# Six layers of local attention and feed-forward: other places for feed-forward pieces, values and the attention output's copy in the engines' orders

### What does this kernel compute?

```python
DEPTH, HEADS, DIM_HEAD, WINDOW = 6, 16, 64, 32       # tokens (4, 1024, 128); inner width 1024; hidden width 341

def attn_layer(x, Wqkv, qs, ksc, Wo):
    q, k, v = heads(split(x @ Wqkv, 3))
    q = l2norm(q) * qs
    k = l2norm(k) * ksc
    q = q * cos * scale + rotate_half(q) * sin * scale
    k = k * cos / scale + rotate_half(k) * sin / scale
    out = local_attention(q, k, v)     # windows of 32: a query sees its window and the one before it
    return merge(out) @ Wo

def ffn_layer(x, g, bln, W1, b1, W2, b2):
    xn = layernorm(x) * g + bln
    a, gate = split(xn @ W1 + b1, 2)
    return a * gelu(gate) @ W2 + b2

x = x + layernorm(linear_attention(layernorm(x)))    # the start, 32 heads of 4
y = layernorm(x)
for i in range(DEPTH):
    y = attn_layer(shift_tokens(y), Wqkv[i], q_scale[i], k_scale[i], Wo[i]) + y
    y = ffn_layer(shift_tokens(y), ln_g[i], ln_b[i], W1[i], b1[i], W2[i], b2[i]) + y
out = x + layernorm(y)
```

### Which lines change?

In slots in which gelus are computed (chunk lag 3, ahead of the last slots), VectorE instead of ScalarE copies the attention outputs out of PSUM, ahead of the row minima. VectorE writes the attention's sum `Y` (`write_y`) behind the row minima instead of ahead of them. On TensorE the second pieces of the product with W1 (`up(f, 1)`) go ahead of the projection of queries and keys; the transposes of the normalized rows (`to_features`) go behind the transposes of the probabilities; the values go ahead of the product with Wo in slots where a sum begins, one slot in four, and stay behind it in the others; and the first pieces (`up(f, 0)`) go behind the outputs.

```diff
--- before.py
+++ after.py
@@ -608,6 +608,11 @@
                     dve.wait_ge(*copied(u - (RAW_RING - QUADS)))
                     dve.tensor_copy(raw[:, u % RAW_RING, :], V_PS).then_inc(v_kept, 1)
 
+            def keep_o(n):
+                if (u := unit(n, OT_LAG)) is not None:
+                    dve.wait_ge(o_done, u + 1)
+                    dve.tensor_copy(oT[:, u % O_RING, :], QO_PS[:, 0:2 * P]).then_inc(o_kept, 1)
+
             for n in range(SLOTS):
                 l_now = parts(n)[0]
 
@@ -615,8 +620,8 @@
                     steps[n](1)
                 if n < UNITS + QT_LAG and chunk(n, 4) is None:
                     invert_sums(n)
-                if (u := unit(n, YW_LAG)) is not None and u % QUADS == QUADS - 1 and u < UNITS - 1:
-                    write_y(u)
+                if n < UNITS and chunk(n, 3) is not None:
+                    keep_o(n)
                 if (u := unit(n, MIN_LAG)) is not None:
 
                     l, t, j = parts(u)
@@ -631,6 +636,8 @@
                     last.then_inc(min_done, 1)
                 if n >= UNITS + QT_LAG and chunk(n, 4) is None:
                     invert_sums(n)
+                if (u := unit(n, YW_LAG)) is not None and u % QUADS == QUADS - 1 and u < UNITS - 1:
+                    write_y(u)
                 if n != LAST_NORMAL_SLOT and (f := chunk(n, 1)) is not None:
                     stats(f)
                 if result(n, "stats") == 0:
@@ -833,7 +840,7 @@
             for n in range(SLOTS):
                 if n == 3:
                     keep_input(1)
-                if not squares_first(n):
+                if not squares_first(n) and not (n < UNITS and chunk(n, 3) is not None):
                     keep_o(n)
                 if (f := chunk(n, 3)) is not None:
                     gelu(f, 0)
@@ -996,6 +1003,17 @@
 
 
 
+            def sum_begins(n):
+
+                return unit(n, Y_LAG) is not None and unit(n, Y_LAG) % QUADS == 0
+
+            def values(u, n):
+                l, t, j = parts(u)
+
+                wait(pe, v_kept, u)
+                wait(pe, min_done, through(n, MIN_LAG))
+                project(V_PS, l, t, j, slice(2, 3)).then_inc(v_done, 1)
+
             TURNS = ((0, 0), (1, 1), (0, 1), (1, 0))
 
             def outputs(u, n):
@@ -1016,6 +1034,8 @@
 
 
             for n in range(SLOTS):
+                if n < UNITS and (f := chunk(n, 3)) is not None:
+                    up(f, 1)
                 if (u := unit(n, 0)) is not None:
                     l, t, j = parts(u)
                     if j == 0:
@@ -1029,12 +1049,8 @@
 
                     wait(pe, qsum_done, u)
                     project(QK_PS[:], l, t, j, slice(0, 2)).then_inc(proj_done, 1)
-                if n < UNITS and (f := chunk(n, 3)) is not None:
-                    up(f, 1)
                 if (f := chunk(n, 4)) is not None:
                     down(f)
-                if n < UNITS and (f := chunk(n, 2)) is not None:
-                    to_features(f)
                 if (u := unit(n, PT_LAG)) is not None:
                     pe.wait_ge(probs_done, u + 1)
 
@@ -1043,7 +1059,7 @@
                     last.then_inc(pT_done, 1)
                 if n == UNITS - 1 + O_LAG:
                     outputs(UNITS - 1, n)
-                if n >= UNITS and (f := chunk(n, 2)) is not None:
+                if (f := chunk(n, 2)) is not None:
                     to_features(f)
                 if (u := unit(n, QT_LAG)) is not None:
                     pe.wait_ge(kscale_done, u + 1)
@@ -1058,6 +1074,8 @@
                                             rot[:, u % ROT_RING, 0, 2 * c:2 * c + 2].rearrange("p h d -> p (h d)"),
                                             ident[:])
                     last.then_inc(qkT_done, 1)
+                if unit(n, V_LAG) is not None and sum_begins(n):
+                    values(n - V_LAG, n)
                 if (u := unit(n, Y_LAG)) is not None:
                     l, t, j = parts(u)
                     if unit(n, QT_LAG) is None:
@@ -1075,16 +1093,10 @@
                         up(f, 2)
                     else:
                         up(f, 1)
-                if (u := unit(n, V_LAG)) is not None:
-                    l, t, j = parts(u)
-
-                    wait(pe, v_kept, u)
-                    wait(pe, min_done, through(n, MIN_LAG))
-                    project(V_PS, l, t, j, slice(2, 3)).then_inc(v_done, 1)
+                if unit(n, V_LAG) is not None and not sum_begins(n):
+                    values(n - V_LAG, n)
                 if n < UNITS and (f := chunk(n, 0)) is not None:
                     to_tokens(f)
-                if n < UNITS and (f := chunk(n, 2)) is not None:
-                    up(f, 0)
                 if (u := unit(n, S_LAG)) is not None:
                     l, t, j = parts(u)
                     if n <= O_LAG:
@@ -1108,8 +1120,8 @@
                         to_tokens(f)
                     if (f := chunk(n, 3)) is not None:
                         up(f, 2)
-                    if (f := chunk(n, 2)) is not None:
-                        up(f, 0)
+                if (f := chunk(n, 2)) is not None:
+                    up(f, 0)
                 if n == 2:
 
                     transposes(xn, 1, LOCAL[1], F_PS[1], a_xn2, a_xn2T_ps)
```

### What does the profiler show before the change?

How to read it: one execution, slowest core, us unless ns; L and a number is a source line. 1 busy time by engine, 2 the same in 40 slices (tenths; PEclk the granted TensorE clock), 3 DMA queues, 4 the chain that set the end, 5 groups by cost and what they waited for, 6 DMA issues and landing times.

```text
span 617.2 us, 18389 instructions; the slowest of 8 cores (612.5 to 617.2 us)
## 1 busy us (share of the span) xinstructions
PE 574.4 (93%) x6237; PEld 419.4 (68%) x6237; DVE 532.9 (86%) x2207; ACT 504.3 (82%) x1674; POOL 470.8 (76%) x522
## 2 busy tenths in 40 slices
PE   5747999999999999999999999999999999999993
PEld 5414776777766777766777767777767777777762
DVE  3288999898899898899898899898899898899735
ACT  1316988998998988998988998988988988998972
POOL 1038999698779798779798879798879797889721
PEclk9858999999999999999999999999999999999997
DMA  6801221211333211333321333311233321111100
GB/s 144 258 3 39 77 68 52 64 52 40 89 93 103 69 51 38 90 92 104 72 53 36 85 91 105 75 52 40 79 92 104 74 54 39 41 49 46 42 25 21
DMA packets 60098, 43.21 MB, mean 70 GB/s; under 512 B 16103, under 2 KB 59110, under 8 KB 60006
## 3 DMA queue, kind: packets, MB, share of 16 engines
q1 hardware_dynamic: 60006, 42.05, 25.4%
HBM read 18.10 MB, written 0.33 MB: 30 GB/s over the span
## 4 chain that ended last, share of the span: by engine, by line
DVE 44%; PE 43%; ACT 7%; issue 2%; POOL 2%; DMA 1%; SPq 0%; ACTq 0%; DVEq 0%
PE bank L940 13%; DVE scores L628 7%; DVE rot_memory L587 6%; DVE sumsq L571 6%; PE bank L1011 5%; PE bank L971 4%; PE bank L1069 4%; PE bank L1100 4%; PE bank L1057 4%; DVE rot_memory L585 4%; PE bank L1042 4%; DVE bank L586 4%; DVE rot_memory L592 3%; DVE sumsq L597 3%; PE bank L993 2%
## 5 line engine op out<-in xcount | busy, mean ns | idle before, releaser
L940 PE MATMUL bank<-wqkv,X 128*128 128x512 f32 x480 | 212.5, 525 | 14.9 <-DVE rot_memory L592 8.6
L724 POOL TENSOR_TENSOR rnorm<-sumsq,half_neg 128x8 f32<-128x8 f32 x120 | 197.0, 1642 | 6.8 <-DVE sumsq L597 6.8
L862 ACT ACTIVATE probs<-scores,rowmin 128x96 f32<-128x96 f32 x480 | 173.4, 370 | 0.2
L702 POOL TENSOR_TENSOR probs<-probs,rsum 128x384 f32<-128x384 f32 x120 | 99.1, 826 | 61.3 <-DVE rsum L602 59.8
L628 DVE CUSTOM_DVE_ANT_0 scores<-bank,masks,rnorm 128x96 f32<-128x96 f32 x480 | 121.6, 309 | 3.8 <-PE bank L1100 2.0
L818 ACT ACTIVATE square<-bank 128x512 f32<-128x512 f32 x120 | 71.8, 598 | 58.6 <-PE bank L940 58.6
L940 PEld LDWEIGHTS bank<-wqkv,X 128*128 128x128 f32 x480 | 73.8, 192 | 32.3 <-issue 18.3
L715 POOL TENSOR_TENSOR rot_memory<-rot_memory 128x256 f32<-128x256 f32 x120 | 87.6, 730 | 9.7 <-DVE rot_memory L587 9.7
L862 ACT ACTIVATION_READ_ACCUMULATOR probs<-scores,rowmin 128x1 f32 x480 | 94.3, 197 | 0.0
L1011 PE MATMUL bank<-pT,vs_memory 96*64 96x64 f32 x1920 | 82.2, 228 | 0.7 <-ACT pT L845 0.7
L733 POOL TENSOR_TENSOR rot_memory<-rot_memory,rnorm 128x256 f32<-128x256 f32 x120 | 76.1, 634 | 8.2
(11 more groups left out here) (112 smaller groups left out, 852.8 us busy)
## 6 DMA issues: line engine op xcount, KB each, us to landing
vs_memory<-raw_memory SPq DMA_DIRECT2D x120, 96.0 KB, 2.0
wqkv<-in_Wqkv SPq DMA_DIRECT2D x24, 384.0 KB, 3.8
vs_memory<-raw_memory SPq DMA_DIRECT2D x120, 64.0 KB, 2.0
wo<-in_Wo SPq DMA_DIRECT2D x6, 512.0 KB, 6.9
vs_memory<-raw_memory SPq DMA_DIRECT2D x96, 32.0 KB, 1.9
w<-in_W SPq DMA_DIRECT2D x6, 341.0 KB
w<-in_W SPq DMA_DIRECT2D x6, 128.0 KB
vs_memory<-no_keys SPq DMA_DIRECT2D x24, 32.0 KB, 1.9
```

What stands on the lines that cost most here:

```text
L702: pool.tensor_tensor(probs[:, r], probs[:, r], rsum[:, r, :, None].broadcast_to([P, QH, GK]), ALU.mult).then_inc(probs_done, 1)
L724: pool.tensor_tensor(rnorm[:, u % NORM_RING, :], sumsq[:, r, 1, :], half_neg[:, 0:2 * QH], ALU.pow).then_inc(rnorm_done, 1)
L862: last = act.activation(probs[:, u % PROB_RING, h, :], scores[:, u % SCORE_RING, h, :], ACT.Exp, bias=rowmin[:, u % SCORE_RING, h:h + 1], ...
L940: return pe.matmul(dst, X[:, WIN + t * P:WIN + (t + 1) * P], wqkv[:, l % 2, j, columns].rearrange("p a n -> p (a n)"), start=True, stop=True)
```

### How fast was the old version?

| | before |
|---|---|
| median of 3 runs | 617.58 us (617.16 to 618.02) |
| the profiled execution | 618.94 us, span 617.2 us on its slowest core |
| spans of the 8 cores | 612.5 to 617.2 us |
| TensorE busy | 574.4 us, 93% |
| VectorE busy | 532.9 us, 86% |
| ScalarE busy | 504.3 us, 82% |
| GpSimd busy | 470.8 us, 76% |
| chain that ended last | VectorE 44%, TensorE 43%, ScalarE 7% |

### Did it help?

The edit saved 1.5% of the run time.

| | before | after |
|---|---|---|
| median | 617.72 us (617.16 to 618.02) | 607.99 us (607.57 to 608.85) |
| ratio | | 0.9845, 95% interval 0.9828 to 0.9862 |
| the profiled execution | 618.94 us, span 617.2 us | 608.85 us, span 606.9 us |
| VectorE busy | 532.9 us, 86% | 539.1 us, 89% |
| ScalarE busy | 504.3 us, 82% | 499.3 us, 82% |

A forecast was written before the change was run, and what follows sets the result against it. TensorE was taken to set the pace, busy 515.6 of 524.0 us. 617.6 less 5.5 (transposes) less 1 (row minima) is about 611; with half a microsecond or more given back, 612.0 us, likely between 608.0 and 616.5.

The forecast's parts named there:

- The main cause: TensorE: transposes of normalized rows behind the probabilities' transposes end a lost wait, about 1.0 us a layer, 5.5 us in all.
- The step that failed: Gelu slots: without the outputs' copy (0.39 us) ScalarE's gelus start earlier; VectorE, waiting 1.28 us, has room for 0.41 us.
- VectorE's smaller slack: VectorE: a shorter period shrinks its slack and its lag turns up as other waits; half a microsecond or more given back.
- A step credited wrongly: VectorE: writing the sums after the row minima removes most of TensorE's 1.3 us wait for them, counted as 1 us.
- the W1 pieces cost and give nothing: TensorE: W1 product pieces are moved, not removed; they cost TensorE nothing unless gelu comes late.
- The way to slower: VectorE, 92% busy, becomes the pace with 16 more copies, delaying minima and transposes 0.3 to 0.5 us; about 621 us; slower 0.09.

### Why was the prediction right in its direction and too small in its size?

The kernel became 9.7 us faster, from 617.72 to 607.99 us. The forecast was 612.0 us, 5.6 us less, with a range from 608.0 to 616.5; the time lies at its low edge, a hundredth of a us below it.

**The main cause, foreseen.** TensorE ran its matmuls in the order of its loop, and once per chunk it stood before the transposes of the normalized rows while the probabilities' transposes, next in the order, had their data: the group behind the projection of queries and keys started 1.43 us after it instead of 0.96. With these transposes put behind the probabilities' and nothing else changed, the kernel took 611.59 us, 6.0 us less; with them put back into the changed kernel it took 612.92 us, 4.9 us more than the change. The prediction had 5.5 us for it, worked out from distances between starts, 0.47, 0.42 and an estimated 0.1 us in the three chunks of a layer; in the trace of the kernel with this part alone the slots of transposes and gelus are 6.1 us shorter: 0.51, 0.19 and 0.43 us for the chunks of a layer in the order of their slots. The printed waits alone (3.1 us) would have given half. The 0.19 us, 1.0 us in all, don't hang on the place alone: with the transposes put back into the changed kernel these slots stayed short. The Trainium skill, "TensorE: Matmul & The Clock Gate", section "Step-by-step: what each phase is for", says that only weight loads are pulled ahead and that matmuls keep program order; the trace agrees, since the probabilities' transposes started 1.66 us after the projection when they stood behind the others, and 0.96 us after it, without a wait, when they stood first.

**The step that failed: the copy was priced at nothing.** The prediction said that with the outputs' copy taken off ScalarE the gelus start earlier and VectorE has room for the copy, and then gave no gain for it and half a us or more back for VectorE's smaller slack. Added to the moved transposes, the copy's move alone took the kernel from 611.59 to 608.07 us, 3.5 us, all that was left. In one gelu slot of these two kernels the load of ScalarE's function table, which stands ahead of the gelus and behind the copy, moved 0.5 us earlier against the projection (from 0.52 us behind it to 0.02 ahead). VectorE's wait for gelus in the even middle fell from 20.8 to 6.2 us; 16 copies of about 0.40 us, 6.4 us in all, went in its place, and so did 4.0 us of waits for TensorE that hadn't been there (2.0 us for the outputs to copy, 2.0 us for the W1 product that the gelus are multiplied with): VectorE came out ahead, though busier.

It then finished what TensorE waits for in the following slots sooner. The wait for X ahead of a layer's first projection went away (1.6 us over the slots before it), and slots behind gelus shrank (with the 20 slots of a layer counted from 0, slots 11 and 12 by 1.4 us, 3 and 4 by 0.7, 8 by 0.3). In slot 11 of the third layer the values start 0.44 us behind the product with Wo instead of 0.69, though no wait is printed there in either kernel. The prediction didn't count the X wait of 1.1 us in 4, though the view of TensorE's waits shows it beside the others; the distance between starts makes it 0.3 us each. That the copy's move gives the 3.5 us is measured; that the earlier table load is the link is read from the timelines, since no kernel kept the copy on ScalarE and put it behind the load.

**A step credited wrongly: the sums written behind the row minima.** It was given most of 1.3 us. With the values and the sums back in their old places the changed kernel took 607.20 us, against 607.99 with them moved, within the intervals of each other. The printed wait that was to go, 1.3 us in 6 before, stayed: 1.0 us in 5 in the changed kernel, and 1.1 in 5 with these parts put back or never moved. So the prediction's 1 us from it didn't come. Four of the waits stand in the slot behind one in which a sum is written, about 0.19 us each in every one of these kernels. Of the 2.9 us that the slots with late row minima (3, 4, 11 and 12) did lose, 2.1 us came with the copy's move. So of the 3.5 us beside the transposes the forecast had 0.1 us net: 1 us for this, and nearly all of it given back for VectorE's smaller slack. The lag that it gave this back for did turn up, as a wait of 1.2 us in 5 for the rotation of the queries and keys, but it cost nothing in sum: with the values and the sums in their old places it is gone and the slots' sum is the same (531.85 and 531.77 us).

**Right beside the moved copy: the W1 pieces cost and give nothing.** With both back in their old places the changed kernel took 607.83 us. The matmuls moved between neighbouring slots, whose sum stayed (61.31 and 61.30 us). With the copy on ScalarE they seem to matter, as told below.

**The way to slower didn't happen.** VectorE was feared to become the pace with 16 copies more, at about 621 us. It is 94% busy now instead of 92%, and the two waits of TensorE that remain on it in the middle (1.2 us in 5, 1.0 in 5) show how near it is. What the fear overlooked is that the copy went into time in which VectorE stood, and that the gelus came earlier.

**The parts overlap.** With only the copy put back on ScalarE the changed kernel took 609.33 us, 1.3 us more and not 3.5: the slots before a layer's first projection stayed short there. The timelines point to the first W1 pieces, which stand behind the outputs in that kernel: ScalarE's copy finds the outputs ready, where it waited 0.16 us before, and the table load ahead of that slot starts 5.12 us before the next projection, against 4.77 us with the pieces in the old place and 5.38 us with the copy moved too. X is then ready 0.15 us before it is needed. In the slots where this gives no lead (4.23 against 4.22 us) the one behind stays 0.16 us longer. It stays open whether these pieces alone would do it, since no kernel moved them without the values and the sums.

The Trainium skill, "ScalarE: Activation LUTs", section "What ACT_TABLE_LOAD costs", gives 1283 ns for the load and about 1380 ns more for a drain at every switch. The trace agrees with the first (1.28 us) and shows no second: before, a copy of 0.39 us began at 295.37, the load at 295.77, and the load's end at 297.05 was followed by the gelu at 297.07. Here a switch costs 1.3 us by measurement, and what counted was the work placed ahead of the load, which delays the whole chain behind it.

### What carries over to other kernels?

In an in-order engine that is nearly full, put the step that waits for data behind one that has its data, and price the wait by the distance between starts against a plain slot, not by the printed idle. Then look at the nearly full second engine: where it stands and waits for a third, an operation moved onto it from that third engine can cost less than the wait that it takes away, and the lead pays in the slots behind, where the first engine waits for the second. Go through all such waits in the list, the small ones too, since one cause can remove several at once, and look at which of them really go: the wait for the row minima was 1.0 to 1.3 us in every kernel here.

### What the chip showed beyond that

VectorE's copy of the outputs, 128x256 float32 out of PSUM, took 0.39 to 0.43 us, ScalarE's 0.36 to 0.39: moving it was about even in work. And the slots of this program repeat so closely (before, slot 17 took 5.34 to 5.35 us in each of the last five layers, 5.61 in the first) that losses of 0.1 us a slot can be read from one trace. The slowest core after (core 1) still had a single stall that core 5 had not, a ScalarE copy that waited 2.3 us for a transfer, behind it 1.75 us of TensorE:

```profile
ACT raw_memory L814 <- DMA vs_memory<-raw_memory: 2.3, 1, 2.3
```

```profile
81.57 0.63 PE L1073 MATMUL bank<-ident,rot_memory 128*128 128x128 f32 x4 [1.75 <-ACT oT L819]
```
